# Products of ones in the prologue, rank biases and folds moved, another order of transfers, and x's low part last in layer 0's up products

## The diff under test

The products for the first rank bias no longer precede the condition's product but follow it; TensorE multiplies `ones` with itself 10 times at its start, 2 times before the first rank product and 6 times before `rank_side_b(0, 0)`, and nothing reads the result. The biases of stage 1 are written in the prologue, each once its stage 0 values have been read. Both samples' folds of stage 0 are taken before `mid_tiles(0)`; `FOLDS` is now one order for both stages. `mid_tiles` does all products with x's high part, then those with its low part. Base 1 loads into w1's buffer, so it waits for the condition's product only, and the transfers of x and of stage 1's W2 chunks interleave. ScalarE and VectorE run their copies, casts and splits in another order.

```diff
...
 MID_PAIRS = BLOCKS
 
 
-FOLDS = [[(0, 0), (1, 0), (0, 1), (1, 1)], [(0, 0), (0, 1), (1, 0), (1, 1)]]
+FOLDS = [(0, 0), (0, 1), (1, 0), (1, 1)]
 
 
 PARTS = [[(0, 0, THIRD), (1, THIRD, N)],
...
         h_lo = sb("h_lo", [P, RING, 2, N], f32r)
 
         w2s = [w2_0, w2_1]
+        bases = [base_w, w1s]
         sets = [(wa_hi, wa_lo), (wb_hi, wb_lo)]
 
         up_ps = pb("up_ps", [P, 4, N])
...
         MOD_PS = up_ps[:, 1, 0:B * 2 * E]
         LRA_PS, LRB_PS = down_ps[:, 0, 0:D], down_ps[:, 1, 0:D]
         EFF_PS = [down_ps[:, 2 + b, :] for b in range(B)]
+        SPIN_PS = up_ps[:, 3, 0:P]
         GATE_PS = down_ps[:, 2, 0:B * E]
 
         s_small = sem("small_loaded")
...
                 sp.dma_start(x[:, blk, :, :], xT[:, blk, :, :]).then_inc(s_x[blk], 16)
 
             def load_base(stage):
-                sp.dma_start(base_w[:, :, :], base[stage, :, :, :]).then_inc(s_base[stage], 16)
+                sp.dma_start(bases[stage][:, :, :], base[stage, :, :, :]).then_inc(s_base[stage], 16)
 
             load_w2(0, 0)
             load_w2(0, 1)
...
             load_w2(0, 3)
             load_x(0)
             load_x(1)
+            load_w2(1, 0)
             load_x(2)
-            for c in range(CHUNKS):
-                load_w2(1, c)
-            sp.wait_ge(s_eff, KT * B)
+            load_w2(1, 1)
+            load_w2(1, 2)
+            sp.wait_ge(s_hc, 1)
             load_base(1)
             load_x(3)
+            load_w2(1, 3)
             for q in range(PAIRS):
                 sp.dma_start(landing[:, q, :], experts[E, :, q, :]).then_inc(s_land[q], 16)
 
...
 
             rank_a(0)
             rank_b(0, 0)
+            rank_b(0, 1)
             x_half(0)
             x_half(1)
-            rank_b(0, 1)
+            gelu_pair(0, ACT.Gelu, no_bias)
             x_half(2)
-            gelu_pair(0, ACT.Gelu, no_bias)
             gelu_pair(1, ACT.Gelu, no_bias)
+            gelu_pair(2, ACT.Gelu, no_bias)
             act.wait_ge(s_fold, B * KT)
             rank_a(1)
             rank_b(1, 0)
             x_half(3)
-            gelu_pair(2, ACT.Gelu, no_bias)
             rank_b(1, 1)
 
             def weight_hi(unit, q):
...
 
             def effective(stage, lh, b):
                 dve.wait_ge(s_base[stage], 16)
-                dve.wait_ge(s_fold, stage * B * KT + FOLDS[stage].index((lh, b)) + 1)
+                dve.wait_ge(s_fold, stage * B * KT + FOLDS.index((lh, b)) + 1)
                 n = slice(lh * P, (lh + 1) * P)
-                at = stage * B * KT + FOLDS[stage].index((lh, b)) + 1
+                at = stage * B * KT + FOLDS.index((lh, b)) + 1
                 if at > 1:
                     dve.wait_ge(s_eff, at - 1)
                 v.tensor_tensor(eff[:, b, :, :],
                                 EFF_PS[b].rearrange("p (k n) -> p k n", k=KT)[:, :, n],
-                                base_w[:, :, n], ALU.add).then_inc(s_effrd, 1)
+                                bases[stage][:, :, n], ALU.add).then_inc(s_effrd, 1)
                 dve.wait_ge(s_effrd, at)
                 step(v.tensor_copy(eff_hi[stage][:, b, :, n], eff[:, b, :, :]))
                 v.tensor_tensor(eff_lo[stage][:, b, :, n], eff[:, b, :, :],
...
                                            ALU.add).then_inc(s_evac, 1)
 
             effective(0, 0, 0)
+            effective(0, 0, 1)
+            effective(0, 1, 0)
             x_rest(0, 0)
-            effective(0, 1, 0)
             x_rest(1, 0)
-            effective(0, 0, 1)
             effective(0, 1, 1)
+            mid_split(0)
             x_rest(2, 0)
-            mid_split(0)
             mid_split(1)
-            x_rest(3, 0)
             mid_split(2)
             effective(1, 0, 0)
+            x_rest(3, 0)
             effective(1, 0, 1)
             weight_lo(0, 0)
             effective(1, 1, 0)
...
                 mm(dst, w_hi, v_hi, start=False, stop=False)
                 return mm(dst, w_hi, v_lo, start=False, stop=stop)
 
-            def rank_bias(stage):
-                for side, dst in enumerate((LRA_PS, LRB_PS)):
-                    at = P + (2 * stage + side) * D
-                    mm(dst, auxs[:, 0:P], auxs[:, at:at + D], start=True, stop=True)
+
+            def spin(times):
+                for _ in range(times):
+                    mm(SPIN_PS, ones[:, :], ones[:, :], start=True, stop=True)
+
+            def rank_bias(stage, side):
+                at = P + (2 * stage + side) * D
+                mm((LRA_PS, LRB_PS)[side], auxs[:, 0:P], auxs[:, at:at + D], start=True,
+                   stop=True)
 
             def rank_rows(dst, rows_sb, r, k, part):
                 quad = 32 * (r % 4)
...
                 pe.wait_ge(s_lra_sb, stage + 1)
                 pe.wait_ge(s_lrb_sb, KT * stage + lh + 1)
                 if lh == 1:
-                    pe.wait_ge(s_effrd, stage * B * KT + FOLDS[stage].index((0, b)) + 1)
+                    pe.wait_ge(s_effrd, stage * B * KT + FOLDS.index((0, b)) + 1)
                 for k in range(KT):
                     at = k * D + lh * P
                     last = mm(EFF_PS[b][:, at:at + P], lr_a[:, b, k * P:(k + 1) * P],
                               lr_b[:, lh * P:(lh + 1) * P], start=True, stop=True)
                 last.then_inc(s_fold, 1)
 
-            pe.wait_ge(s_aux, 16)
-            rank_bias(0)
+            pe.wait_ge(s_const, 1)
+            spin(10)
             pe.wait_ge(s_w1, 16)
             pe.wait_ge(s_cnorm, 1)
             for n in range(KT):
...
                     last = mm(HC_PS[:, n * B:(n + 1) * B], w1s[:, k, n * P:(n + 1) * P],
                               cnorm[:, k, :], start=k == 0, stop=k == KT - 1)
             last.then_inc(s_hc, 1)
+            pe.wait_ge(s_aux, 16)
+            rank_bias(0, 0)
+            rank_bias(0, 1)
+            spin(2)
             pe.wait_ge(s_diag, 1)
             rank_side_a(0, 0)
             pe.wait_ge(s_modprod, 1)
...
                 last = mm(MOD_PS, ones[:, :], mod_prod[:, :, k, :], start=k == 0, stop=k == KT - 1)
             last.then_inc(s_modps, 1)
             rank_side_a(0, 1)
+            spin(6)
             rank_side_b(0, 0)
+            pe.wait_ge(s_lra_sb, 1)
+            rank_bias(1, 0)
             fold(0, 0, 0)
+            fold(0, 0, 1)
             rank_side_b(0, 1)
             fold(0, 1, 0)
+            fold(0, 1, 1)
+            rank_bias(1, 1)
+
 
             def mid_tiles(blk):
                 b = blk // HALVES
-                pe.wait_ge(s_xlo, blk + 1)
+                pe.wait_ge(s_xhi, blk + 1)
                 if blk == 0:
                     pe.wait_ge(s_mod, 1)
                 for lt in range(KT):
                     tile = blk * KT + lt
-                    pe.wait_ge(s_eff, FOLDS[0].index((lt, b)) + 1)
+                    dst = up_ps[:, tile % 4, :]
+                    n = slice(lt * P, (lt + 1) * P)
+                    pe.wait_ge(s_eff, FOLDS.index((lt, b)) + 1)
                     if tile >= 4:
                         pe.wait_ge(s_gelu, tile - 3)
                     for k in range(KT):
-                        n = slice(lt * P, (lt + 1) * P)
-                        last = product(up_ps[:, tile % 4, :], eff_hi[0][:, b, k, n],
-                                       eff_lo[0][:, b, k, n], x_hi[:, blk, k, :],
-                                       x_lo[:, blk, k, :], k == 0, k == KT - 1)
+                        mm(dst, eff_lo[0][:, b, k, n], x_hi[:, blk, k, :], start=k == 0, stop=False)
+                        mm(dst, eff_hi[0][:, b, k, n], x_hi[:, blk, k, :], start=False, stop=False)
+                pe.wait_ge(s_xlo, blk + 1)
+                for lt in range(KT):
+                    n = slice(lt * P, (lt + 1) * P)
+                    for k in range(KT):
+                        last = mm(up_ps[:, (blk * KT + lt) % 4, :], eff_hi[0][:, b, k, n],
+                                  x_lo[:, blk, k, :], start=False, stop=k == KT - 1)
                     last.then_inc(s_up, 1)
 
             def mid_down(blk):
...
                     pe.wait_ge(s_eff, 2 * KT * B)
                 for dt in range(KT):
                     tile = blk * KT + dt
-                    pe.wait_ge(s_eff, KT * B + FOLDS[1].index((dt, b)) + 1)
+                    pe.wait_ge(s_eff, KT * B + FOLDS.index((dt, b)) + 1)
                     if tile >= 4:
                         pe.wait_ge(s_evac, tile - 3)
                     for k in range(KT):
...
                     last.then_inc(s_mdown, 1)
 
             mid_tiles(0)
-            fold(0, 0, 1)
-            fold(0, 1, 1)
             mid_tiles(1)
-            rank_bias(1)
             rank_side_a(1, 0)
+            mid_tiles(2)
             rank_side_a(1, 1)
             rank_side_b(1, 0)
-            mid_tiles(2)
             pe.wait_ge(s_eff, B * KT)
             fold(1, 0, 0)
             fold(1, 0, 1)
```

## The computation

```python
# layer 0 (RANK = 8, D = 256)
c = layernorm(cond) * ln_gamma + ln_beta
h = gelu(c @ W1 + bias1)
w = h @ W2 + bias2                       # W2: 256 x 8192
a1, b1, a2, b2 = [t.reshape(B, D, R) for t in jnp.split(w, 4, axis=-1)]
u = jnp.einsum('btd,bdr->btr', x, a2)
mid = gelu(x @ base_down + jnp.einsum('btr,blr->btl', u, b2))
v = jnp.einsum('blr,btl->btr', b1, mid)
out = mid @ base_up.T + jnp.einsum('bkr,btr->btk', a1, v)
x = x + (x + out)
# layer 1 (4 experts and a shared one, H = 1024)
for e in range(E):
    y = gelu(x @ ew1[e] + eb1[e]) @ ew2[e] + eb2[e]
    out1 = out1 + w_be[:, e][:, None, None] * mask[e][None, :, None] * y
x = x + (out1 + x + gelu(x @ sw1 + sb1) @ sw2 + sb2)   # the x inside is layer 1's residual
```

## Where the time went without the edit

| | before |
|---|---|
| median of 3 runs | 322.56 us (322.14 to 324.04) |
| the profiled execution: its own time | 323.34 us |
| the profiled execution: span | 321.6 us |
| TensorE (PE) busy | 309.3 us, 96% |
| VectorE (DVE) busy | 173.4 us, 54% |
| ScalarE (ACT) busy | 113.2 us, 35% |
| granted clock | 1.0 of full speed in all 40 slices |
| share of PE in the chain that ended last | 91% |
| DMA, five slices from the start (8 us each) | 233, 411, 406, 341, 319 GB/s |

### One profiled run, no edit

One profiled execution on the slowest core, in us unless ns is written; L12 is line 12 of the kernel. 1 busy time (PEld: TensorE's weight loads), 2 busy tenths in 40 slices (PEclk: granted clock), 3 DMA queues, 4 the chain that ended last, 5 costly groups with the idle time before them and its releaser, 6 DMA issues.

```text
span 321.6 us, 3793 instructions
## 1 busy us (share of the span) xinstructions
PE 309.3 (96%) x1504; PEld 252.8 (79%) x1504; DVE 173.4 (54%) x267; ACT 113.2 (35%) x180; POOL 1.4 (0%) x22
## 2 busy tenths in 40 slices
PE   3889999999999999999999999999999999999995
PEld 2467778888888888888888888888888888888884
DVE  2047699867774825366626357443674353534442
ACT  3542476651325331344322343223352313131310
POOL 1000000000000000000000000000000000000000
PEclk9999999999999999999999999999999999999999
DMA  7998900000703220022400042101010000000101
GB/s 233 411 406 341 319 4 3 0 0 2 254 7 113 85 65 0 2 65 66 130 2 0 7 127 69 61 24 44 0 65 2 0 0 0 2 0 0 65 3 65
DMA packets 6370, 24.46 MB, mean 76 GB/s; under 512 B 712, under 2 KB 712, under 8 KB 5328
## 3 DMA queue, kind: packets, MB, share of 16 engines
q1 hardware_dynamic: 6352, 24.22, 21.3%
HBM read 22.12 MB, written 2.10 MB: 75 GB/s over the span
## 4 chain that ended last, share of the span: by engine, by line
PE 91%; DMA 4%; DVE 2%; issue 1%; SPq 1%; ACT 0%; DVEq 0%
PE down_ps L669 15%; PE up_ps L669 15%; PE down_ps L670 15%; PE up_ps L670 15%; PE down_ps L671 15%; PE up_ps L671 14%; DMA w<-w 4%; PE down_ps L681 2%; PE down_ps L708 1%; DVE eff L458 1%; DVE eff_lo L463 0%; PE down_ps L831 0%; PE down_ps L676 0%; DVE eff_hi L462 0%; SPq L231 0%
## 5 line engine op out<-in xcount | busy, mean ns | idle before, releaser
L475 DVE CAST h_hi<-act_out 128x1024 fp32r<-128x1024 f32 x48 | 33.3, 694 | 113.7 <-ACT act_out L327 113.7
L327 ACT ACTIVATE act_out<-up_ps,bias_sel 128x512 f32<-128x512 f32 x64 | 44.1, 689 | 118.6 <-PE up_ps L671 118.6
L477 DVE TENSOR_TENSOR h_lo<-act_out,h_hi 128x1024 fp32r<-128x1024 f32 x48 | 58.8, 1226 | 1.6
L669 PE MATMUL up_ps<-x_hi,wa_lo 128*128 128x512 f32 x128 | 49.9, 390 | 0.0
L671 PE MATMUL up_ps<-x_lo,wa_hi 128*128 128x512 f32 x128 | 49.9, 390 | 0.0
L670 PE MATMUL up_ps<-x_hi,wa_hi 128*128 128x512 f32 x128 | 49.9, 389 | 0.0
L669 PE MATMUL down_ps<-h_hi,wa_lo 128*128 128x512 f32 x128 | 49.8, 389 | 0.0
L671 PE MATMUL down_ps<-h_lo,wa_hi 128*128 128x512 f32 x128 | 49.8, 389 | 0.0
L670 PE MATMUL down_ps<-h_hi,wa_hi 128*128 128x512 f32 x128 | 49.8, 389 | 0.0
L327 ACT ACTIVATE act_out<-up_ps,par 128x512 f32<-128x512 f32 x32 | 21.8, 688 | 47.3 <-PE up_ps L671 47.3
L669 PEld LDWEIGHTS down_ps<-h_hi,wa_lo 128*128 128x128 f32 x128 | 24.0, 188 | 5.0
(11 more groups left out here) (122 smaller groups left out, 315.0 us busy)
## 6 DMA issues: line engine op xcount, KB each, us to landing
landing<-experts SPq DMA_DIRECT2D x20, 512.0 KB, 4.0
w<-w SPq DMA_DIRECT2D x8, 1024.0 KB, 15.9
x<-xT SPq DMA_DIRECT2D x4, 512.0 KB, 14.4
yT<-x SPq DMA_DIRECT2D x8, 256.0 KB, 2.1
base_w<-base SPq DMA_DIRECT2D x2, 256.0 KB, 6.5
par<-small SPq DMA_DIRECT2D x1, 313.0 KB, 2.9
w1s<-w SPq DMA_DIRECT2D x1, 256.0 KB, 3.5
auxs<-aux SPq DMA_DIRECT2D x1, 36.0 KB
```

The lines of the kernel that those rows point to most:

```text
L327: a.activation(act_out[:, pair % 2, j, :], up_ps[:, 2 * (pair % 2) + j, :], func, **bias(j)).then_inc(s_gelu, 1)
L475: v.tensor_copy(hi, src).then_inc(s_hi, 1)
L477: v.tensor_tensor(lo, src, hi.bitcast(fp32), ALU.subtract).then_inc(s_split, 1)
L669: mm(dst, w_lo, v_hi, start=start, stop=False)
```

## Expected

TensorE was taken to bound the kernel. Gains of 2 + 1 + 1.8 + 1.1 = 5.9 us, with about 1 us returning as waits, gave a forecast of 317.6 us, range 315.6 to 320.6.

## On the chip

The edit saved 0.81% of the run time.

| | before | after |
|---|---|---|
| median (lowest to highest) of 11 runs each | 323.02 us (322.13 to 324.45) | 320.54 us (317.58 to 321.84) |
| ratio, 95% interval | | 0.9919 (0.9894 to 0.9944) |
| the profiled execution: its own time | 323.34 us | 321.6 us |
| the profiled execution: span | 321.6 us | 319.8 us |
| first up product of layer 0 | 22.54 us | 24.35 us |

The kernel is 0.8% faster, a little under half of the forecast gain, and its runs spread over 4.3 us. Ratios leave out executions over 1.5% above the fastest of the same kernel, which touches one experiment alone (half of the rank products, five of eleven executions). Seven of the eleven executions of the kernel after, the median one among them, have a mean granted clock of 0.983 to 0.989; the fastest, 317.58 us, has 1.0, but so have two of 321.64 and 321.73 us.

What follows compares the result with a forecast made beforehand.

Steps and rivals of the forecast that it cites:

- forecast gain: Whole kernel: terms summing to 5.9 us, of which about 1 us returns as waits; 317.6 us predicted.
- near 20.9: 2 us gained: Prologue: layer 0's up products, no longer held by ScalarE's lr_b copy, start near 20.9 us, 2 us gained.
- the full rate throughout: Products of ones keep TensorE at work, so it runs at 2.4 GHz throughout: 1 us more gained.
- The strongest way to the other side: Prologue: clock stays low, six products of ones last 3.6 us, up products start near 28.1, kernel ends at 325.9 us.
- The stretch behind the start: Up products to expert stage: folds and wait between blocks (1.7 to 1.9 us) and rank_bias(1) (1.1 us) leave.
- 1 us of new waits: Layer 1's w2 chunks and folds: about 1 us returns as waits, their copies now behind three Gelu pairs.
- ScalarE's copy held the old start: Old prologue: ScalarE makes lr_b's second half at 21.34, behind two casts of x, holding up products to near 22.9.
- What x_hi first saved: Up products: they need only x_hi, ready near 20.2; eight x_hi products precede the x_lo products waiting for VectorE.

## Looking back

### Why the prediction was wrong, and where it was right

The main cause of the measured outcome: the new order shortens the stretch from the first up product of layer 0 to the expert stage by 3.54 us (29.39 against 32.93), and the up products start 1.81 us later than before (24.35 against 22.54). They start later because two folds and the bias products of stage 1 now stand ahead of them while TensorE, as in the kernel before, ran most of the prologue at 1.2 GHz. The products of ones do not change that as placed: with all of them left out, the up products start at 24.33. (The third rank step, below, is `rank_side_b(0, 0)`, the products with the third chunk of W2.) Forecast were 317.6 us and 1.5% off; measured were 320.54 us and a ratio of 0.9919 (0.9894 to 0.9944), within the 1% that had been given a chance of 0.17. That 320.54 lies inside the forecast range, which ends at 320.6, is owed to its width and not to the mechanism.

- **The failed step: the up products were to start "near 20.9: 2 us gained", with "the full rate throughout" and two folds and a bias product more ahead of them.** No price was put on those at the slow rate, which the old prologue had to the end. With no products of ones at all, it took 9.15 us at that rate from the third rank step at 15.18 to the first up product, so a start at 24.33, where the kernel before needed 7.38 us. With the products of ones, in the profiled execution, the clock rose early (the condition's product took 0.99 us, without ones 1.84), fell at 8.8 us in the wait for the first chunk of W2, and came back at 19.1. At the slow rate the six products of ones ahead of the third rank step took 2.93 us, where 1.60 were measured at the full rate, and that step began at 17.74 instead of about 15.2. The up products started at 24.35, 3.45 us after the forecast. In a run that spread the ones over five places of the prologue (14, 3, 2, 1 and, ahead of the third rank step, 4) and held the full rate, they started at 20.69, with a span of 316.1 us; so the 20.9 was right for a rate that this kernel does not hold reliably. The fastest of the change's own eleven executions has a span of 315.8 us, which by the 295.4 us behind the start makes an estimated start of 20.4; seven of the eleven have a mean granted clock below 0.99. What makes the rate fall stays open.
- **From the third rank step on it is TensorE's own pace, not transfers or copies.** From there to the first up product it took 6.0 us in five traces at the full rate and 9.15 us in two at the slow one (full again only for the last folds and bias), with the same products and the same wait of 0.46 or 0.47 us for the copy of lr_b. In eight of the nine traces of the changed order the remainder, from the first up product to the end of the span, is 295.4 to 295.5 us, against 299.1 before. In the ninth, with half of the rank products left out and no ones, it is 298.1 us: there the slow rate lasted through the first block of up products, which took 5.29 us where the change takes 2.90.
- **What the products of ones are worth as placed: nothing measurable.** Without them the ratio is the same, 0.9919 (0.9884 to 0.9954), an interval that leaves room for about 1 us either way; alone on the old kernel they give 0.9991 (0.9971 to 1.001). They can go either way: against the trace without ones (start 24.33), the best placed ones brought the start to 20.69, 3.64 us earlier, and the worst case, nine of them ahead of the first rank step (two with the change) while the rate was still slow, to 25.33, 1.00 us later, because they are then slow themselves and stand ahead of useful work.
- **The strongest way to the other side** was this very mechanism, the low clock with the six products filling more than their wait. It was priced at 325.9 us, with the clock low until the up products start. It came true in part, with 2.93 us for the six against 3.6, and the folds at the full rate again (1.16 us for eight instructions). It deserved a share of the central value and not only of the tail.
- **The stretch behind the start was right, and a little small.** Forecast were 2.9 us, with 1 us of new waits taken off; measured 3.54. Of these, 1.13 us is the rate of the first block, and the rest the new order. The first block took 2.90 us where it took 4.03, the 1.71 us of folds and waiting between the blocks are gone, and so is rank_bias(1) with 1.06 us: 3.90 us. Given back were 0.36, mostly one wait of 0.48 us for ScalarE's copy of lr_b, where 1 us had been allowed. The forecast read the old start as 22.9; the trace has it at 22.54, so the two blocks before took 4.03 and 2.97 us and not 3.7 and 2.75. The difference, which is all that the sum uses, hardly moves.
- **That ScalarE's copy held the old start was right.** With the ones alone in the old order, the second half of the ranks was done by 18.4 us, and TensorE idled 3.33 us until the copy behind two casts of x; the up products started at 22.54, to the hundredth as before. In the new order the copy follows its product at once.
- **What x_hi first saved was not isolated.** In the kernel after, the first up product ran at 24.35, while the x_lo split began at 24.64 and took about 1.2 us; the eight x_hi products cover that. This is read from the trace alone. The order of transfers was not tried by itself either.

The Trainium skill, page "TensorE: Matmul & The Clock Gate", section "What's actually happening", says that activity releases the slow default and that the moment varies from run to run. This case's traces agree: ten products of ones brought the full rate by the end of their 4.11 us in one execution and had not by the end of 4.63 us in another. The same section has the rate fall after idle time; one trace here has it fall at 9.8 us with TensorE busy throughout the microseconds around it, and there the measurement decides.

### What to carry to other kernels

Price filler products at the slow rate as well as the fast one, and put them where TensorE waits even at the slow rate; ahead of useful work they turn a missed warm-up into a delay. When runs of one kernel spread by 4 us, look for one point of the trace after which nearly everything is equal (here 295.4 us in eight traces of nine) and ask what moves it. Moving small products out of a stretch in which the engine is full is not free: 1.77 us came back ahead of it at the slow rate. The gain behind the start, 295.4 to 295.5 us against 299.1, stood in every trace that had reached the full rate by the first up product; in the one trace that had not, most of it was gone (298.1).

### What the runs showed that was not expected

- A busy TensorE is no guarantee of the full rate. Without any ones it was busy from 5.97 to 14.5 us, with the condition's product, the biases and the 32-column rank products, and stayed at the slow rate to the end of them. With ones spread between these products the clock still fell at 9.8 us, at no idle time at all.
- A mean clock of 1.0 does not say that the rate was full. The kernel before shows 1.0 in every slice, yet its fold took 1.19 us at 21.69 us and 0.61 at 26.57; a slow rate that lasts from the start is not marked. The duration of a product of known shape tells it: 1.96 us or 1.12 us for the 32 instructions of a rank step.
- An early full rate can be lost again where it is needed. In one execution with the ones alone in the old order, the slowest of its ten at 324.61 us, the rate fell at about 21.0 us in the idle time ahead of the up products, which then took 5.27 us for the first block against 4.03 where the clock rose during it.
